# Two column tiles of 64 in place of four of 32 for the scores of the masked attention layers

## The chip, the cores and the metric
One core of one Trainium2 chip runs the whole program. The metric is the time of one execution on the device in microseconds, as the median of several runs.

## The reference
Eight batches of 56 tokens with 128 features go through four layers. Each layer is cross-attention to a context of 1500 keys with 16 heads of 8 features, and then a feed-forward part. Layers 1 and 2 mask the scores. Cut to what matters here (layer 2; layer 1 has a mask by batch, query and key, and layers 0 and 3 have none):

```python
energy = jnp.einsum('bhse,bhke->bhsk', qh, kh) * scale      # (8, 16, 56, 1500)
keep = padding_mask[:, None, None, :] & tri_mask[None, None, :, :]
energy = jnp.where(keep, energy, neg)
attn = jax.nn.softmax(energy, axis=-1)
out = jnp.einsum('bhsk,bhke->bhse', attn, vh)
```

## The kernel before
The kernel is written engine by engine, in a fixed order, with semaphores between the engines. A number `g` counts layer and batch together (g = 8 * layer + batch, 32 in all). For each `g` the keys are walked in 12 tiles of 125 keys (`kt`).

Scores are computed with the keys on the PSUM partitions and the 16 * 56 = 896 pairs of head and query on the columns. `kq` holds the keys as stationary operand: in each of four `quad`s (four heads each) the rows are the high half of the keys, the low half, and the high half again (3 x 32 rows), and a row of ones for the maxima. `qb` is the moving operand, the queries, high and low halves. In a masked layer (`g // B in MASKED`) 28 further rows follow: for one half of the queries (`part`, SH = 28 queries) the mask of the keys stands in `kq`, and a unit matrix in `qb`, so that the product adds the mask. So a masked layer has, for each quad, two passes of 4 heads x 28 queries = 112 columns over 125 rows, where an unmasked layer has one of 224 columns over 97 rows.

`by_columns` cuts each such product into column tiles: 32 keys at a time are the stationary operand, and their scores go to PSUM partitions 0, 32, 64 and 96. In a trace each matmul has two records, a LDWEIGHTS (the engine PEld) and a MATMUL (PE); an fp32 matmul has two such pairs. A masked key tile has 4 quads x 2 parts x 4 column tiles = 32 matmuls for its scores (64 instructions), an unmasked one 16.

Between the scores of one key tile and the next, TensorE does other work in the order of `aux_slots`: "S" items (scores of the fp16 high halves, `khi` and `qn`, 500 keys at a time, from which the row maxima of the next `g` are taken by VectorE at line 1369 or 1373), "K" and "V" items (projections of the context for `g + 2` and `g + 1`), "M" (the maxima turned into a row, line 827), "D" (denominators), "C" (counts of masked keys, layers 0 and 1 only), and `values` (line 866: the probabilities times V, fp32). The S, K, V, C and D items go through `by_columns` with tiles of 32, and the values (18 columns) and the maxima (1 column) are on tiles of 32 too. ScalarE takes the exponential of a key tile (line 1077) when its scores are complete. SyncE copies the keys into the rows of `kq` (`spread_keys`, after the scores of g - 2 are complete).

Of the kernel before, what the change touches and what calls it, by code (L numbers as in the profile page):

```python
# [34 lines left out]
SH = S // 2  # L35
# [243 lines left out]
def build(nc, a, out):  # L279
# [3 lines left out]
    with ExitStack() as ctx:  # L283
        def sb(name, shape, dt):
            return ctx.enter_context(nc.sbuf_tensor(name, shape, dt))
# [16 lines left out]
        qb = sb("qb", [P, 2, QUADS, HQ, S], F16)  # L302
# [162 lines left out]
        def keys_loaded(g):  # L465

            return 16 * 12 * (g // 2 + 1)

        def rows_loaded(g):

            return 32 * ((masks_before(g) + 1) // 2)
# [235 lines left out]
        def _(pe):  # L707
            mm = nc.tensor.matmul

            def by_columns(out_, weights_, moving, start=True, stop=True):  # L710

                cols = weights_.shape[1]
                for m in range(0, cols, 32):
                    n = min(32, cols - m)
                    last = mm(out_[m:m + n], weights_[:, m:m + n], moving, start=start, stop=stop)  # L715
                return last

# [72 lines left out]
            def side(item):  # L790
# [4 lines left out]
                if kind == "K":  # L795
                    if i == 0:
                        pe.wait_ge(ctx_in[g % 3], 16 * (g // 3 + 1))
                    last = by_columns(ps[:, bk, 0:KP], kvw[:, l, 0:D], ctxT[:, g % 3, i * KP:(i + 1) * KP])
                elif kind == "V":
                    for j in range(4):  # L800
                        kt = 4 * i + j
                        last = by_columns(ps[0:KK, bk, j * D:(j + 1) * D], ctxT[:, g % 3, kt * KK:(kt + 1) * KK],
                                          kvw[:, l, D:2 * D])
                elif kind == "S":
                    c, k = divmod(i, KS)
                    if i == 0:
                        if g % B == 0:
                            pe.wait_ge(first_qn_done, l + 1)
                        else:
                            pe.wait_ge(qn_done, l * (B - 1) + g % B)  # L810
                    q2 = qn[:, g % 2, :, :].rearrange("p h s -> p (h s)")
                    last = by_columns(ps[0:chunk(g), bk, 0:KP], q2[:, c * chunk(g):(c + 1) * chunk(g)],
                                      khi[:, g % 2, k * KP:(k + 1) * KP])
                elif kind == "D":
                    pe.wait_ge(oc_done, g + 1)
                    last = by_columns(ps[:, bk, 0:2 * S], perm, oc[:, :, :].rearrange("p r s -> p (r s)"))
                elif kind == "C":
                    pe.wait_ge(maskk_done, min(g, B) + 1)
                    for kt in range(KT):
                        of = ones_b[0:KK, :] if g < B else pad_k[0:KK, g - B, kt:kt + 1].broadcast_to([KK, P])  # L820
                        last = by_columns(ps[:, bk, 0:S], of, mask_k[0:KK, kt, :], start=kt == 0, stop=kt == KT - 1)
                else:
                    if i == 0:
                        pe.wait_ge(mx_done, g + 1)
                    w = chunk(g)
                    for j, c in enumerate(range(4 * i, min(4 * i + 4, chunks(g)))):
                        last = mm(ps[0:1, bk, j * w:(j + 1) * w], mx[0:w, g % 2, c:c + 1], id16[0:w, 0:w], start=True, stop=True)  # L827
                last.then_inc(aux_filled, 1)

            def scores(g, kt):  # L830

                n = g * KT + kt
                if kt == 0:
                    pe.wait_ge(kq_in[g % 2], keys_loaded(g))
                    if g // B in MASKED:
                        pe.wait_ge(hot_in, 32)
                        pe.wait_ge(rows_in[g % 2], rows_loaded(g))
                    pe.wait_ge(qb_done, g + 1)
                    pe.wait_ge(mrow_done, 2 * (g + 1))
                if n >= 2:  # L840
                    pe.wait_ge(exp_done, n - 1)
                masked = g // B in MASKED
                for quad in range(QUADS):
                    dst = ps[:, 2 * (kt % 2) + quad // 2, (quad % 2) * 224:(quad % 2 + 1) * 224]
                    keys = slice(kt * KK, kt * KK + P)
                    if masked:
                        for part in range(2):
                            of = slice(part * SH, (part + 1) * SH)
                            last = by_columns(dst.rearrange("p (h s) -> p h s", s=S)[:, :, of], kq[0:97 + SH, g % 2, part, quad, keys],
                                              qb[0:97 + SH, g % 2, quad, :, of])  # L850
                    else:
                        last = by_columns(dst, kq[0:97, g % 2, 0, quad, keys], qb[0:97, g % 2, quad, :, :].rearrange("p h s -> p (h s)"))
                last.then_inc(scores_done, 1)
# [18 lines left out]
            def attention(l):  # L872
                for g in range(l * B, (l + 1) * B):
                    if g % B == 0:
                        for item in head_items(g)[N_AUX:]:
                            side(item)
                        scores(g, 0)
                    for kt, slot in enumerate(aux_slots(g)):
                        for item in slot[BEFORE]:
                            side(item)  # L880
                        if kt + 1 < KT:
                            scores(g, kt + 1)
                        elif (g + 1) % B:
                            scores(g + 1, 0)
                        for item in slot[BETWEEN]:
                            side(item)
                        if kt or g % B:
                            values(g - (kt == 0), (kt - 1) % KT, 0)
                        for item in slot[HALFWAY]:
                            side(item)  # L890
                        if kt or g % B:
                            values(g - (kt == 0), (kt - 1) % KT, 1)
                    if g % B == B - 1:
                        values(g, KT - 1, 0)
                        values(g, KT - 1, 1)
                side(("D", (l + 1) * B - 1, 0))
# [7 lines left out]
            for ph in program_order():  # L904
                kind, n = ph
# [799 lines left out]
```

## Time and profile before
| | |
|---|---|
| median of 3 runs | 1252.5 us (1251.87 to 1257.52) |
| the profiled execution | 1251.46 us, span 1249.6 us |
| attention loops of layers 0, 1, 2, 3, cut to round numbers | 40 to 213, 373 to 606, 710 to 921, 1015 to 1170 us |
| mean granted clock of TensorE | 0.933 of 2.4 GHz |

The rows by stretch (groups 3 and 7 below) have, in this order: the stretch, its length, the busy time and the number of instructions of PE, PEld, DVE, ACT and POOL, the granted clock of TensorE as a share of 2.4 GHz, the busy share of the DMA engines, and GB/s.

The profile is that of one execution. PE is TensorE's matmuls and PEld its weight loads, DVE is VectorE, ACT is ScalarE. A record of a matmul runs from its start to a modelled end, and records overlap; where many passes follow each other, the distance between starts tells the rate. "issue" as the releaser of an idle time means that the engine waited for nothing that the profile shows.

### The profile page before, as it was taken

Reading aid. Unit: us, or ns where it says so; the run is one execution under the profiler, and the core shown is the slowest. Engines: PE = TensorE matmul, PEld = TensorE weight load, DVE = VectorE, ACT = ScalarE, POOL = GpSimd, SP = SyncE. Lnnn points to the kernel's source line nnn. Section 1 sums busy time; section 2 is a strip of 40 time slices with the busy share of each in tenths; the row PEclk is TensorE's granted clock in tenths of the full one; section 3 lists DMA queues with packets and bytes.
Section 4 is the critical chain, followed back from the end, with each engine's and each line's share of the span. In section 5 each row is a group of like instructions: output and inputs, shape, how many; then the busy total and the mean of one; then the engine's idle time right before and its main releaser. Section 6 shows DMA issues by size and latency. Waiting matters only on the chain.

```text
span 1249.6 us, 55084 instructions
## 1 busy us (share of the span) xinstructions
PE 1039.1 (83%) x24976; PEld 763.3 (61%) x24976; DVE 722.7 (58%) x1851; ACT 632.7 (51%) x852; POOL 228.8 (18%) x189
## 2 busy tenths in 40 slices
PE   6799997788968777777698688887767789999698
PEld 2577766476736655555476366666554557778567
DVE  7788773532267656663313676666538487777222
ACT  3576766233236555555232466665530267777432
POOL 5521210400031111101001522332010032120000
PEclk9899999768989999999698899999988799999789
DMA  6433347100132565556322246556530103332011
GB/s 189 128 100 101 92 114 168 41 1 34 66 103 62 142 141 139 129 131 141 95 68 99 54 102 156 130 133 141 120 99 0 52 27 96 96 90 53 2 51 42
DMA packets 45781, 116.50 MB, mean 93 GB/s; under 512 B 11039, under 2 KB 15100, under 8 KB 45420
## 3 DMA queue, kind: packets, MB, share of 16 engines
q1 hardware_dynamic: 45548, 112.98, 35.4%
q8 instruction: 197, 3.23, 1.1%
q14 instruction: 36, 0.29, 0.1%
HBM read 46.56 MB, written 0.23 MB: 37 GB/s over the span
## 4 chain that ended last, share of the span: by engine, by line
PE 67%; issue 16%; DVE 9%; ACT 4%; POOL 3%; DMA 1%; POOLq 0%; SPq 0%; ACTq 0%; DVEq 0%
PE ps L715 36%; PE ps L866 10%; PE ps L972 7%; PE ps L956 7%; DVE mx_part L1373 2%; DVE masked_scores L1369 1%; DVE klo L1352 1%; PE ps L827 1%; PE ps L928 1%; ACT probs L1077 1%; DVE big L1303 1%; PE ps L1004 1%; ACT big L1129 1%; PE ps L910 1%; POOL rstd L607 1%
## 5 line engine op out<-in xcount | busy, mean ns | idle before, releaser
L1077 ACT ACTIVATE probs<-ps 125x896 f32<-125x896 f32 x384 | 349.7, 918 | 240.7 <-PE ps L715 238.2
L1369 DVE CUSTOM_DVE_ANT_0 masked_scores<-ps,mask_q 112x500 bf16<-112x500 f32 x384 | 244.0, 674 | 133.6 <-PE ps L715 129.7
L715 PE MATMUL ps<-khi,qn 128*32 128x500 f16 (+1 forms) x2880 | 294.5, 387 | 25.5 <-issue 7.0
L866 PE MATMUL ps<-probs,v_aug 125*18 125x112 f32 x6144 | 297.3, 262 | 19.9 <-issue 19.0
L715 PE MATMUL ps<-qb,kq 125*32 125x112 f16 (+1 forms) x9216 | 246.9, 232 | 41.7 <-issue 33.8
L715 PEld LDWEIGHTS ps<-qb,kq 125*32 125x32 f16 (+1 forms) x9216 | 205.9, 99 | 76.2 <-issue 53.9
L1373 DVE TENSOR_REDUCE mx_part<-ps 128x1 f32<-128x500 f32 x336 | 211.0, 671 | 70.4 <-PE ps L715 69.6
L866 PEld LDWEIGHTS ps<-probs,v_aug 125*18 125x18 f32 x6144 | 190.1, 99 | 99.7 <-issue 76.1
L715 PEld LDWEIGHTS ps<-khi,qn 128*32 128x32 f16 (+1 forms) x2880 | 93.9, 96 | 69.3 <-issue 23.4
L715 PE MATMUL ps<-kvw,ctxT 128*32 128x128 f32 (+1 forms) x3072 | 109.8, 277 | 11.8 <-issue 9.7
L715 PE MATMUL ps<-ctxT,kvw 128*32 128x500 f32 (+1 forms) x776 | 105.7, 602 | 12.0 <-DMA xb<-in_xb 9.0
L695 POOL TENSOR_TENSOR qb<-big,m 96x896 f16<-96x896 f16 x32 | 53.7, 1678 | 261.1 <-PE ps L715 260.5
L715 PEld LDWEIGHTS ps<-kvw,ctxT 128*32 128x32 f32 (+1 forms) x3072 | 83.7, 110 | 24.5 <-issue 11.9
L1527 DVE SCALAR_TENSOR_TENSOR x<-ps,sm,x 112x128 f32<-112x128 f32 x84 | 23.6, 345 | 126.8 <-PE ps L972 126.8
L956 PE MATMUL ps<-yT,weights 128*128 128x448 f32 x192 | 84.8, 589 | 5.2 <-ACT probs L1157 5.2
L1352 DVE SCALAR_TENSOR_TENSOR klo<-ps,xb,khi 128x500 f16<-128x500 f32 x96 | 70.1, 732 | 16.1 <-ACT khi L1056 15.8
L1062 ACT ACTIVATE v_aug<-ps 125x512 f32<-125x512 f32 x96 | 58.1, 606 | 32.6 <-PE ps L715 32.5
L1056 ACT ACTIVATE khi<-ps,xb 128x500 f16<-128x500 f32 x96 | 65.0, 678 | 10.9 <-PE ps L715 9.2
L956 PEld LDWEIGHTS ps<-yT,weights 128*128 128x128 f32 x192 | 38.0, 209 | 39.0 <-issue 37.8
L614 POOL TENSOR_TENSOR o_all<-oc,rden 128x112 f32<-128x112 f32 x32 | 13.7, 429 | 240.3 <-DVE rden L1356 240.3
L607 POOL TENSOR_TENSOR rstd<-ve,mhalf 112x4 f32<-112x4 f32 x10 | 10.1, 1013 | 230.0 <-DVE ve L1557 229.9
L1157 ACT ACTIVATE big<-ps,b 128x448 f32<-128x448 f32 x48 | 26.5, 635 | 49.6 <-PE ps L956 49.6
(240 smaller groups left out, 1055.8 us busy)
## 6 DMA issues: line engine op xcount, KB each, us to landing
ctxT<-in_ctxT SPq DMA_DIRECT2D x32, 750.0 KB, 4.7
kq<-khi SPq DMA_DIRECT2D x128, 187.5 KB
weights<-in_moe SPq DMA_DIRECT2D x24, 512.0 KB, 3.3
kq<-khi SPq DMA_DIRECT2D x128, 93.8 KB
kq<-klo SPq DMA_DIRECT2D x64, 187.5 KB
kq<-mask_q SPq DMA_DIRECT2D x32, 328.1 KB
kq<-klo SPq DMA_DIRECT2D x64, 93.8 KB
xw<-in_xw SPq DMA_DIRECT2D x4, 448.0 KB, 4.3
```

Of the source, the lines that this page charges most:

```text
L695: nc.gpsimd.tensor_tensor(qb[0:96, g % 2, :, :, :], src, sel, ALU.mult).then_inc(qb_done, 1)
L715: last = mm(out_[m:m + n], weights_[:, m:m + n], moving, start=start, stop=stop)
L866: last = mm(ps[32 * j:32 * j + VW, BANK_PV, r * T:(r + 1) * T], v_aug[0:KK, g % 2, kt, t8, :], probs[0:KK, n % N_PROBS, t8 * T:(t8 + 1) * ...
L956: last = mm(ps[:, c, 0:TOK], weights[:, w:w + P], yT[:, :], start=True, stop=True)
L972: last = mm(dst, hT[:, c, t * T:(t + 1) * T], weights[:, w:w + D], start=c == 0, stop=c == FC - 1)
L1056: A(khi[:, g % 2, i * KP:(i + 1) * KP], ps[:, bk, 0:KP], ACT.Identity, bias=xb[:, g // B, 0:1]).then_inc(khi_done, 1)
L1062: A(dst, ps[0:KK, bk, :].rearrange("p (k c) -> p k c", c=16), ACT.Copy).then_inc(v_done, 1)
L1077: A(probs[0:KK, n % N_PROBS, :].rearrange("p (a c) -> p a c", a=2), ps[0:KK, 2 * k:2 * k + 2, 0:448], ACT.Exp).then_inc(exp_done, 1)
L1157: A((big0, big1)[e % 2][:, c, :], ps[:, c, 0:TOK], func, bias=b1[:, n, e, c:c + 1])\
L1352: STT(klo[:, g % 2, i * KP:(i + 1) * KP], ps[:, bk, 0:KP], xb[:, g // B, 0:1], khi[:, g % 2, i * KP:(i + 1) * KP], ALU.add, ALU.subtract). ...
L1369: V.tensor_tensor_reduce(out=masked_scores[:, i % 2, :], in0=ps[0:w, bk, 0:KP], in1=mask_q[:, g % 2, k * KP:(k + 1) * KP], scale=1.0, scal ...
L1373: V.reduce_max(mx_part[:, g % 2, c, k:k + 1], ps[:, bk, 0:KP], AX.X).then_inc(smax_done, 1)
```

## The change
`by_columns` takes a width, 32 where none is given, and the scores of the masked layers pass 64. Each product of quad and part is then cut into two column tiles of 64 keys, which write PSUM partitions 0 to 63 and 64 to 127, in place of four of 32. The operands, the 112 moving columns, the banks, the semaphores and all other work are the same. A masked key tile has 16 matmuls for its scores (32 instructions) in place of 32 (64). The instructions of the other engines and their order do not change.

```diff
-            def by_columns(out_, weights_, moving, start=True, stop=True):
+            def by_columns(out_, weights_, moving, start=True, stop=True, width=32):
 
                 cols = weights_.shape[1]
-                for m in range(0, cols, 32):
-                    n = min(32, cols - m)
+                for m in range(0, cols, width):
+                    n = min(width, cols - m)
                     last = mm(out_[m:m + n], weights_[:, m:m + n], moving, start=start, stop=stop)
                 return last
...
                             last = by_columns(dst.rearrange("p (h s) -> p h s", s=S)[:, :, of], kq[0:97 + SH, g % 2, part, quad, keys],
-                                              qb[0:97 + SH, g % 2, quad, :, of])
+                                              qb[0:97 + SH, g % 2, quad, :, of], width=64)
```

The order of TensorE's matmuls early in layer 1 (first key tiles of g = 8), before. `qb,kq` are the scores of a key tile, `khi,qn` an S item, `ctxT,kvw` a K item, `probs,v_aug` one half of the values; the first number of a shape is the width of the column tile:

```order
L715 MATMUL ps<-khi,qn 16x500
L715 MATMUL ps<-qb,kq 32x4x28 x32
L715 MATMUL ps<-ctxT,kvw 32x500 x4
L866 MATMUL ps<-probs,v_aug 18x112 x4
L715 MATMUL ps<-khi,qn 32x500 x3
L715 MATMUL ps<-khi,qn 16x500
L866 MATMUL ps<-probs,v_aug 18x112 x4
```

And the same place after the change:

```order
L715 MATMUL ps<-khi,qn 16x500
L715 MATMUL ps<-qb,kq 64x4x28 x16
L715 MATMUL ps<-ctxT,kvw 32x500 x4
L866 MATMUL ps<-probs,v_aug 18x112 x4
L715 MATMUL ps<-khi,qn 32x500 x3
L715 MATMUL ps<-khi,qn 16x500
L866 MATMUL ps<-probs,v_aug 18x112 x4
```

Nothing has moved; the scores alone are wider and half as many, and they stand between matmuls on tiles of 32 on both sides, in every key tile of the two layers.

## Rows read from the trace of the kernel before
**Rows 1.** The page, busy time, share of the span and instructions by engine:
```profile
PE 1039.1 (83%) x24976; PEld 763.3 (61%) x24976; DVE 722.7 (58%) x1851; ACT 632.7 (51%) x852; POOL 228.8 (18%) x189
```
**Rows 2.** Waits of TensorE by releaser: total, times, longest.
```profile
PE ps L715 <- issue: 60.3, 52, 3.2
PE ps L827 <- DVE mx L1376: 20.3, 20, 1.7
PE ps L866 <- issue: 19.0, 22, 1.8
```
**Rows 3.** Busy time by stretch: the attention loops of layers 0 to 3.
```profile
40.00:213.00 173.00, 163.66 (x4979) 122.68 (x4969) 124.38 (x218) 122.48 (x156) 36.73 (x29) 0.98 0.42 112
373.00:606.00 233.00, 179.66 (x6627) 138.35 (x6616) 135.07 (x399) 132.76 (x164) 30.85 (x29) 0.97 0.52 122
710.00:921.00 211.00, 172.92 (x6244) 131.94 (x6248) 133.17 (x389) 129.23 (x161) 54.80 (x40) 0.98 0.52 124
1015.00:1170.00 155.00, 151.04 (x4548) 117.46 (x4537) 112.98 (x195) 116.23 (x148) 26.22 (x27) 1.00 0.27 68
```
**Rows 4.** Waits of TensorE in 373 to 606 us, layer 1.
```profile
PE ps L715 <- issue: 34.6, 26, 3.2
PE ps L866 <- issue: 10.3, 9, 1.7
```
**Rows 5.** Waits of TensorE in 710 to 921 us, layer 2.
```profile
PE ps L715 <- issue: 23.3, 22, 2.2
PE ps L866 <- issue: 6.8, 9, 1.8
```
**Rows 6.** Timeline of TensorE, layer 1: start, length, what, idle before and releaser.
```profile
440.51 0.52 PE L715 MATMUL ps<-qb,kq 125*32 125x112 f16 x28
442.73 0.23 PE L715 MATMUL ps<-qb,kq 125*32 125x112 f16 x4 [1.69 <-issue]
```
**Rows 7.** Busy time from the end of one wait to the next, layer 1.
```profile
437.74:442.73 4.99, 3.29 (x129) 2.75 (x129) 3.22 (x9) 1.43 (x2) 0.00 (x0) 1.00 0.83 193
442.73:447.11 4.38, 3.26 (x127) 1.91 (x128) 2.06 (x6) 3.59 (x4) 0.00 (x0) 1.00 0.44 159
451.00:456.08 5.08, 3.12 (x126) 2.78 (x126) 1.97 (x6) 3.67 (x6) 1.96 (x2) 1.00 0.15 30
456.08:460.94 4.86, 3.17 (x127) 2.50 (x126) 3.10 (x10) 1.83 (x2) 1.36 (x1) 1.00 0.97 194
```
**Rows 8.** The page, DMA queues: packets, MB, share of 16 engines.
```profile
q8 instruction: 197, 3.23, 1.1%
```
**Rows 9.** Timeline of TensorE: a masked key tile without a wait; an S item.
```profile
820.06 0.60 PE L715 MATMUL ps<-qb,kq 125*32 125x112 f16 x32
820.45 1.08 PE L715 MATMUL ps<-kvw,ctxT 128*32 128x128 f32 x32
...
408.37 0.42 PE L715 MATMUL ps<-khi,qn 128*32 128x500 f16 x4
408.58 0.40 PE L866 MATMUL ps<-probs,v_aug 125*18 125x112 f32 x8
```
**Rows 10.** Timeline of TensorE: passes on one column tile, one after the other.
```profile
60.84 0.49 PE L827 MATMUL ps<-id,mx 128*1 128x128 f16 x6 [1.12 <-DVE mx L1376]
```
**Rows 11.** Groups by shape, weight loads: busy us, mean ns, idle before.
```profile
L972 PEld LDWEIGHTS ps<-weights,big 128*112 128x112 f32 x384 | 43.3, 177 | 3.5 <-issue 3.5
```
**Rows 12.** Timeline of TensorE at two switches between tiles of 32 and 128.
```profile
995.37 1.03 PE L715 MATMUL ps<-khi,qn 128*32 128x500 f16 x12 [0.50 <-DVE qn L1589]
996.33 0.30 PEld L928 LDWEIGHTS ps<-yT,xw 128*128 128x128 f32 x2 [0.41 <-issue]
...
22.57 0.92 PE L928 MATMUL ps<-yT,xw 128*128 128x448 f32 x2
22.94 0.92 PE L928 MATMUL ps<-yT,xw 128*128 128x448 f32 x2
23.79 0.12 PEld L715 LDWEIGHTS ps<-khi,qn 128*32 128x32 f16 x8 [0.65 <-issue]
```

## The prediction
> **What bounds the kernel now.** I read the page first. TensorE is busy for 83% of the span and no other engine for more than 58% [rows 1]. Then the waits by engine and line: TensorE's largest idle time carries the releaser "issue", which means that it waited for nothing the profile knows. It is 60.3 us before line 715 and 19.0 us before line 866; the largest wait for another engine is 20.3 us [rows 2].
>
> Where those 79 us lie, the busy times by stretch show [rows 3]: the four rows are the attention of layers 0, 1, 2 and 3. Layers 0 and 3 (not masked) leave TensorE idle for 173 - 163.66 = 9.3 us and 155 - 151.04 = 4.0 us. The masked layers 1 and 2 leave 53.3 and 38.1 us, of which "issue" is 34.6 + 10.3 = 44.9 us in 35 waits, and 23.3 + 6.8 = 30.1 us in 31 waits [rows 4, 5]. VectorE and ScalarE have slack in both (135 and 133 of 233 us).
>
> The timeline of layer 1 shows what such a wait looks like [rows 6]: 28 of the 32 passes of one key tile run, then TensorE stands still for 1.69 us, then the other 4 come. No semaphore stands between them. Counting TensorE's instructions (matmuls and weight loads) between the ends of such waits gives 129 + 129, 127 + 128, 126 + 126 and 127 + 126 [rows 7]: a wait comes every 252 to 258 instructions, wherever that falls in the program. The queue table names 197 packets of instructions with 3.23 MB [rows 8], 16.4 KB each; with the page's 2 x 24976 instructions of TensorE [rows 1] that is 65 bytes each, some 254 to a packet. So **TensorE waits for its own code**: one fetch brings about 255 instructions, and where TensorE is through them sooner than the next arrives, it stands. In the masked layers 255 instructions take 4.4 to 5.1 us from wait to wait, while the DMA rings are 15% to 97% busy [rows 7]. In layers 0 and 3 there are (4979 + 4969) / 255 = 39 fetches in 173 us and 35.6 in 155 us, one in 4.4 us, and almost no waits: TensorE needs as long for its 255 as the fetch does. A masked key tile has 64 instructions of scores against 32 in the others, for the same work, and these are the shortest in the program.
>
> **The change part by part.**
> *Removed:* 16 matmuls and 16 weight loads per key tile, in 2 layers x 8 batches x 12 = 192 key tiles: 6144 instructions, 24 fetches.
>
> *Streaming, by itself: nothing.* Warm, the 32 passes take 820.45 - 820.06 = 0.39 us [rows 9], 12 ns each: 112 columns at 2.4 GHz are 47 ns, and four column tiles share it. Sixteen passes, two at a time, take 8 x 0.049 = 0.39 us as well. No row shows two tiles of 64 at once. Lower bound 0.39; upper bound, one at a time, from the maxima's passes on a single tile, (0.49 - 0.22) / 5 = 0.054 us for 128 columns [rows 10], 0.047 us for 112: 0.75 us. I take 0.39, because four tiles of 32 do overlap. The wider load hides too: a load of 112 fp32 columns disappears behind each pass of line 972 (384 loads, 0.177 long each, overlap to 43.3 us, 0.113 per pass, with 3.5 us of idle time in all) [rows 11].
>
> The Trainium skill (TensorE: Matmul & The Clock Gate, "Wait — 56ns, not 53.3ns?") says that starts of matmuls never come closer than about 25 ns. By that 32 passes would be 0.80 us, 16 would be 0.40, and the change would give 192 x 0.40 = 77 us of streaming. The 12 ns per pass of rows 9 contradict it, and the sum does not use it.
>
> *Added: two switches of tile width per key tile.* All work around the masked scores stays on tiles of 32. Two switches stand free of other waits [rows 12]. Into the wide tile: twelve 32-wide passes of 500 columns end at 995.37 + 1.03 = 996.40; a record of them is 0.39 long, so the last four start at about 996.02 and stream until 996.23, since such a group takes 408.58 - 408.37 = 0.21 us [rows 9]. The 128-wide load goes out at 996.33, 0.10 later, and its pass starts with the next load, 0.11 later still (two loads, each 0.19 long, within 0.30). Out of it: the 128-wide passes start every 0.37 us (22.57, 22.94), the last at 23.32, and it streams until 23.69; the first 32-wide load goes out at 23.79, again 0.10 later, where in the flow loads run ahead of passes. Eight such loads, 0.10 long each, lie within 0.12, and the second four need the first four's passes started, so the first pass follows within 0.03. So a switch costs 0.10 of waiting plus an uncovered load: 0.13 us with loads of 32 or 64 columns. No row shows 32 to 64, so the bounds are 0 and the 0.21 of the 128-wide case; I take 0.13, since the waiting part is alike in both directions. Per key tile 0.26, in all 192 x 0.26 = 50 us of TensorE.
>
> The Trainium skill (TensorEngine Tiling (Array Packing), "Key Properties") speaks against this change: changing the tiling mode drains TensorE. The 0.10 us of rows 12 agrees; it gives no price.
>
> *The waits for code.* A wait costs its idle time and about 0.17 us of it that is booked as the tail of the last pass (a record runs 0.21, the next pass in the flow starts 0.05 later). Layer 1: 44.9 + 35 x 0.17 = 50.9 us; layer 2: 30.1 + 31 x 0.17 = 35.4 us. Without any, the two stretches would take 233 - 50.9 = 182.1 and 211 - 35.4 = 175.6 us; with the switches (96 x 0.26 = 25.0 each) 207.1 and 200.6. Are there still waits? Layer 1 has (6627 + 6616 - 3072) / 255 = 39.9 fetches left, layer 2 has 36.9: TensorE's own need becomes 5.2 and 5.4 us per fetch, over the 4.4 to 5.1 that one takes. What is left comes from dense stretches (the counts on line 821, the values) and slow fetches. I put it at one fetch in five, 15 of 77, by 0.6 us, an estimate from the spread of rows 7: 9 us. With TensorE no longer late, waits for others that it now hides show a little (those for the maxima are 20.3 us already [rows 2]): 3 us.
>
> *Sum.* 207.1 + 200.6 + 9 + 3 = 419.7 against 444.0: -24 us. The profiled execution took 1251.5 us (span 1249.6), 1.0 below the median of the runs, 1252.5. So 1227.2 profiled, **1228** as a median.
>
> *Moved:* nothing; the other engines' queues are the same. The key copies on SyncE's queue start when a batch's scores are done, so they come sooner and closer together.
>
> **The rivals.**
> *B, the switch costs nothing* between 32 and 64. For it: no row has this pair. Then TensorE needs 182.1 and 175.6 us, 4.6 and 4.8 per fetch, equal to a fetch, so about a quarter of the waits stays (22 us): 444 - 86.3 + 22 = -64: 1188.
> *C, a switch costs 0.21* as into the 128-wide load. 192 x 2 x 0.08 = 31 us more than mine, some of it in place of remaining waits (-5): about +2 us, 1253, no change.
> *D, slower: two tiles of 64 do not run side by side.* Then 0.75 - 0.39 = 0.36 us more for each of 192 key tiles, 69 us, less the 9 us of waits that no longer come: 1228 + 60 = 1288. The point from which it decides: all gain is gone when a key tile costs TensorE 86.3 / 192 = 0.45 us more than now, switches included. Against it: rows 9.
> *E, the idle time is not code*, or fewer instructions do not shorten it. Then only the switches count: +50 us, 1302. Against it: the steady 255. The Trainium skill (Runtime: NRT & Kernel Launch, "Instruction fetch mechanics") has blocks of 256 instructions, as the rows do, and calls the cost mostly hidden; that the rows do not show in layers 1 and 2.
> *F, half of the gain is lost to waits for VectorE and ScalarE* once TensorE is ahead: 1240.
>
> **How the numbers follow.** Mine 0.50 (by itself 1213 to 1241), B 0.15, C 0.13, D 0.10, E 0.04, F 0.08. The prediction is mine, 1228. The range takes in B, C and F, and leaves out D and E: 1186 to 1258. Under 0.5%, 6 us, this kernel's measurement can't tell from no change. Faster: mine, B, F and a little of C, 0.74. Same: most of C, 0.12. Slower: D and E, 0.14.
>
> **What would show it.** Right: the waits "issue" in layers 1 and 2 fall from 75 to about 10 us; instruction packets from 197 to 173; a key tile's scores still last about 0.39 us between first and last start, with a gap of 0.10 before their first load and before the first load behind them; the two stretches shorten by about 19 and 5 us. Layers 0 and 3 stay. Wrong: scores of 0.75 us (D); no gaps at the switches (B); waits that stay every 255 instructions (E, or a fetch that gets slower when the DMA traffic is denser); new waits before line 827 or line 715 for VectorE (F).

## The result, and the profile after

The changed kernel takes **1199.9 us** as a median (1189.2 to 1209.7) against 1252.2 for the kernel before on the same chip: ratio 0.959, 95% interval 0.946 to 0.972. Ratios, here and below, compare fast executions alone, while the medians include the few slow ones. Run again with more rounds beside the experiments below it took 1200.1 us, ratio 0.956 (0.953 to 0.960). The forecast was 1228: the direction and the mechanism held, and the gain, 52 us, was a little over twice the 24 forecast. The two profiled executions are 1251.46 and 1202.77 us, -48.7 us where the sum had -24.

The page after, busy time by engine and the queue of instructions, which answer to [rows 1, 8]:

```profile
PE 1062.4 (88%) x21904; PEld 740.6 (62%) x21904; DVE 722.8 (60%) x1851; ACT 635.0 (53%) x852; POOL 228.6 (19%) x189
...
q8 instruction: 173, 2.83, 1.0%
```

3072 matmuls and as many weight loads are gone, and 24 packets of code with them. The other engines do what they did. The waits of TensorE after (total, times, longest), which answer to [rows 2]:

```profile
PE ps L827 <- DVE mx L1376: 17.6, 20, 1.7
...
PE ps L866 <- issue: 7.5, 7, 2.9
PE ps L715 <- issue: 6.3, 11, 1.0
```

"issue" was 60.3 + 19.0 us and is 6.3 + 7.5. To compare the layers I cut each stretch at an operation that comes once per batch (VectorE's combination of the values, line 1397), from the first batch of a layer to its last, 7 of 8 batches or 84 key tiles. Busy time of those stretches, layers 1 and 2, before (columns as in [rows 3]):

```profile
401.21:606.44 205.23, 153.93 (x5729) 120.23 (x5720) 113.62 (x332) 114.75 (x142) 25.35 (x25) 0.98 0.57 134
738.30:921.93 183.63, 147.76 (x5393) 113.73 (x5384) 112.29 (x325) 111.71 (x140) 41.57 (x33) 0.99 0.58 137
```

And after:

```profile
403.14:576.94 173.80, 163.46 (x4438) 109.50 (x4432) 113.69 (x332) 115.93 (x142) 25.29 (x25) 0.98 0.68 158
712.01:875.39 163.38, 156.27 (x4102) 104.84 (x4096) 112.50 (x326) 113.14 (x140) 41.64 (x33) 1.00 0.66 153
```

Layer 1 is 31.4 us shorter and layer 2 is 20.3; layers 0 and 3, cut in the same way, went from 145.8 to 146.9 and from 132.6 to 132.3. The whole difference is in the masked layers, as forecast.

Two key tiles of layer 2 after, on TensorE's timeline, answer to [rows 9]:

```profile
757.91 0.58 PE L715 MATMUL ps<-qb,kq 125*64 125x112 f16 x16
758.42 0.39 PE L866 MATMUL ps<-probs,v_aug 125*18 125x112 f32 x8
758.63 0.40 PE L715 MATMUL ps<-khi,qn 128*32 128x500 f16 x4
758.84 0.38 PE L866 MATMUL ps<-probs,v_aug 125*18 125x112 f32 x8
759.03 0.40 PE L715 MATMUL ps<-khi,qn 128*32 128x500 f16 x4
759.36 0.58 PE L715 MATMUL ps<-qb,kq 125*64 125x112 f16 x16
```

The sixteen wide passes still start within 0.37 us (the median over both layers), so two tiles of 64 do run side by side. The switches can be read off too: from the start of the last S item to the first wide pass it is 759.36 - 759.03 = 0.33 us, where the S item streams for 0.21, and from the first wide pass to the values it is 758.42 - 757.91 = 0.51, where streaming is 0.39. That is 0.12 us each, 0.24 per key tile.

### The profile page after: what moved, and what is told of

Read it like the earlier page. It is cut to its first block, busy times and chain, and to the rows that moved or that the text cites. A ratio compares the mean times of both kernels' runs of the same rounds, so it can differ in the third digit from the quotient of the medians.

```text
span 1201.0 us, 48940 instructions
## 1 busy us (share of the span) xinstructions
PE 1062.4 (88%) x21904; PEld 740.6 (62%) x21904; DVE 722.8 (60%) x1851; ACT 635.0 (53%) x852; POOL 228.6 (19%) x189
## 4 chain that ended last, share of the span: by engine, by line
PE 73%; issue 11%; DVE 9%; ACT 4%; POOL 3%; DMA 0%; POOLq 0%; SPq 0%; ACTq 0%; DVEq 0%
PE ps L715 39%; PE ps L866 11%; PE ps L972 7%; PE ps L956 7%; DVE mx_part L1373 2%; PE ps L827 1%; DVE klo L1352 1%; DVE masked_scores L1369 1%; PE ps L928 1%; PE ps L1004 1%; DVE big L1303 1%; ACT big L1129 1%; PE ps L910 1%; ACT probs L1077 1%; PE ps L730 1%
## 5 line engine op out<-in xcount | busy, mean ns | idle before, releaser
L715 PE MATMUL ps<-khi,qn 128*32 128x500 f16 (+1 forms) x2880 | 285.4, 386 | 18.4 <-DVE mx_part L1369 5.1
L866 PE MATMUL ps<-probs,v_aug 125*18 125x112 f32 x6144 | 284.4, 261 | 8.4 <-issue 7.5
L715 PE MATMUL ps<-qb,kq 97*32 97x224 f16 (+1 forms) x6144 | 232.5, 240 | 12.9 <-ACT qb L1069 7.6
L866 PEld LDWEIGHTS ps<-probs,v_aug 125*18 125x18 f32 x6144 | 174.2, 99 | 95.4 <-issue 63.3
L715 PEld LDWEIGHTS ps<-qb,kq 97*32 97x32 f16 (+1 forms) x6144 | 174.9, 105 | 85.7 <-issue 61.5
L715 PEld LDWEIGHTS ps<-khi,qn 128*32 128x32 f16 (+1 forms) x2880 | 83.5, 95 | 57.1 <-DVE mx_part L1369 14.5
L715 PE MATMUL ps<-kvw,ctxT 128*32 128x128 f32 (+1 forms) x3072 | 104.0, 275 | 2.1 <-DVE mx_part L1369 0.8
L715 PEld LDWEIGHTS ps<-kvw,ctxT 128*32 128x32 f32 (+1 forms) x3072 | 79.8, 109 | 14.7 <-DVE mx_part L1373 5.5
L1352 DVE SCALAR_TENSOR_TENSOR klo<-ps,xb,khi 128x500 f16<-128x500 f32 x96 | 70.0, 732 | 15.9 <-ACT khi L1056 15.7
L1062 ACT ACTIVATE v_aug<-ps 125x512 f32<-125x512 f32 x96 | 58.1, 605 | 22.5 <-PE ps L715 17.6
## 6 DMA issues: line engine op xcount, KB each, us to landing
kq<-mask_q SPq DMA_DIRECT2D x32, 328.1 KB
```

Source lines behind the costliest of these rows:

```text
L866: last = mm(ps[32 * j:32 * j + VW, BANK_PV, r * T:(r + 1) * T], v_aug[0:KK, g % 2, kt, t8, :], probs[0:KK, n % N_PROBS, t8 * T:(t8 + 1) * ...
L1062: A(dst, ps[0:KK, bk, :].rearrange("p (k c) -> p k c", c=16), ACT.Copy).then_inc(v_done, 1)
L1352: STT(klo[:, g % 2, i * KP:(i + 1) * KP], ps[:, bk, 0:KP], xb[:, g // B, 0:1], khi[:, g % 2, i * KP:(i + 1) * KP], ALU.add, ALU.subtract). ...
```

## The experiments

A number for waits for code is used below that is finer than the page's idle time. In the two masked stretches of the kernel before, 73 distances between neighbouring starts of TensorE's instructions (matmuls and weight loads) are over 0.6 us, and 58 of them lie exactly 256 instructions, or a multiple of that, apart. So at every 256th instruction I took the largest distance between neighbouring starts (less 20 ns, and only where that was over 150 ns), and summed them over the two stretches. I call it the fetch gaps. What is left of the two stretches is TensorE's own time. It holds everything else: the work, the switches, waits for other engines, and what a lower granted clock costs (the stretches of layer 1 ran at 0.94 to 1.00, those of layer 2 at 0.96 to 1.00).

Medians of all runs, ratios to the kernel before run beside them. That kernel took 1247.1 to 1254.9 us beside the different sets, so two medians a few us apart are not a difference by themselves; the ratio is the fairer column:

| kernel | median us | ratio, 95% | packets of code | two stretches us | fetch gaps us | own time us |
|---|---|---|---|---|---|---|
| before | 1252.2 | | 197 | 388.9 | 93.9 | 295.0 |
| changed | 1199.9 | 0.959 (0.946 to 0.972) | 173 | 337.2 | 16.5 | 320.7 |
| changed, again | 1200.1 | 0.956 (0.953 to 0.960) | 173 | 335.2 | 15.9 | 319.3 |
| halves of 56 | 1256.2 | 1.006 (1.003 to 1.010) | 197 | 392.7 | 49.8 | 342.9 |
| quads 0, 1 wide | 1229.8 | 0.986 (0.981 to 0.991) | 185 | 365.6 | 37.5 | 328.1 |
| quads 0, 2 wide | 1241.5 | 0.992 (0.988 to 0.995) | 185 | 366.0 | 13.3 | 352.7 |
| all layers wide | 1222.6 | 0.980 (0.976 to 0.983) | 161 | 334.9 | 16.0 | 318.9 |
| before, few bytes | 1223.5 | 0.982 (0.978 to 0.987) | 197 | 359.8 | 67.7 | 292.1 |
| whole array | 1189.8 | 0.956 (0.952 to 0.959) | 161 | 321.4 | 1.5 | 319.9 |
| 64 around too | 1186.2 | 0.953 (0.948 to 0.957) | 161 | 321.9 | 3.8 | 318.1 |
| 128 around too | 1193.8 | 0.958 (0.954 to 0.962) | 143 | 327.3 | 2.5 | 324.8 |
| 16 passes of 32 | 1179.8 | 0.943 (0.938 to 0.948) | 173 | 326.3 | 31.3 | 295.0 |
| before, paced | 1254.2 | 1.003 (1.000 to 1.006) | 197 | 393.4 | 94.8 | 298.6 |
| 64 around, paced | 1186.5 | 0.948 (0.944 to 0.952) | 161 | 321.9 | 4.1 | 317.8 |

**Halves of 56: the instructions back, all else kept.**

```diff
                         for part in range(2):
-                            of = slice(part * SH, (part + 1) * SH)
-                            last = by_columns(dst.rearrange("p (h s) -> p h s", s=S)[:, :, of], kq[0:97 + SH, g % 2, part, quad, keys],
-                                              qb[0:97 + SH, g % 2, quad, :, of], width=64)
+                            for h in (0, 2):
+                                of = slice(part * SH, (part + 1) * SH)
+                                last = by_columns(dst.rearrange("p (h s) -> p h s", s=S)[:, h:h + 2, of],
+                                                  kq[0:97 + SH, g % 2, part, quad, keys],
+                                                  qb[0:97 + SH, g % 2, quad, h:h + 2, of], width=64)
```

> The change, with each pass of 112 columns of the masked scores cut in two of 56 (32 passes of 64-wide tiles per key tile). Streaming, tile widths and switches are those of the changed kernel; the instruction count is that of the kernel before (197 packets of code). Theory 'code': the waits for code come back, and they swallow most of the switches, since TensorE's need rises from 3.5 to 3.9 us per fetch and a fetch takes over 4.4: 1250 to 1265 us, at or a little above before. If the gain of the change came from the wider tiles and not from fewer fetches (rival E and its kin): about 1200, as the changed kernel. With switches almost free (B) it would be as before, 1250.

Measured 1256.2 us: the gain is gone once the instruction count is back, and rival E with it. The theory's number was met, but the experiment is less clean than I wrote. A timeline of it (layer 2):

```profile
860.40 0.70 PE L715 MATMUL ps<-qb,kq 125*64 125x56 f16 x32
861.04 0.39 PE L868 MATMUL ps<-probs,v_aug 125*18 125x112 f32 x8
```

The 32 half passes take 0.51 us from first to last start (median), not 0.37: 16 ns each. From the first pass to the next work it is 0.64 us here (861.04 - 860.40) and 0.51 in the changed kernel. So some 0.12 us per key tile, 23 us in all, is streaming that I had called equal, and the fetch gaps that came back, 49.8 - 16.5, are 33 us. Together they are the 56 us, of which only the 33 are waits for code.

**Quads 0 and 1, and quads 0 and 2: half of the instructions saved, with two and with four switches.**

```diff
-                                              qb[0:97 + SH, g % 2, quad, :, of], width=64)
+                                              qb[0:97 + SH, g % 2, quad, :, of], width=64 if quad < 2 else 32)
```

```diff
+                                              qb[0:97 + SH, g % 2, quad, :, of], width=64 if quad % 2 == 0 else 32)
```

> Width 64 for quads 0 and 1 of a masked key tile, 32 for quads 2 and 3: two switches per key tile as in the changed kernel, but only half of the instructions are saved (12 fetches). Theory 'code': TensorE needs about 4.4 us per fetch, on the edge of what a fetch takes, so part of the waits is back: 1215 to 1230. If the number of fetches does not matter: 1200.

> Width 64 for quads 0 and 2, 32 for 1 and 3: the same instruction count as with quads 0 and 1, but four switches per key tile in place of two, 384 more. Switch at 0.13 us as forecast: +50 us of TensorE, of which waits for code take back some 15: 30 to 38 us slower than quads 0 and 1. Switch at 0.11 (what the starts in the changed kernel's trace suggest): 25 to 32. Switch nearly free net (0.05, what would explain the whole surprise of 25 us): 5 to 15.

Measured 1229.8 us, as expected, and 1241.5. Half of the instructions give a third of the gain (0.014 of the time against 0.041 to 0.044), since the number of switches is that of the full change. The second pair of switches costs 11.8 us of the time. It would be wrong to read 0.03 us per switch from that. One key tile of each, first with two and then with four switches:

```profile
851.63 0.70 PE L715 MATMUL ps<-qb,kq 125*64 125x112 f16 x24
852.16 0.36 PE L866 MATMUL ps<-probs,v_aug 125*18 125x112 f32 x8
```

```profile
850.86 0.93 PE L715 MATMUL ps<-qb,kq 125*64 125x112 f16 x24
851.62 1.01 PE L715 MATMUL ps<-ctxT,kvw 128*32 128x500 f32 x8
```

From the first pass of the scores to the next work it is 0.53 us in one and 0.76 in the other; over all clean key tiles the medians differ by 0.236 us for two switches, 0.118 each. Across the two stretches own time rises by 24.6 us, and the fetch gaps fall by 24.2. Layer 1 is not a clean pair, though: the granted clock is 0.95 in it with two switches and 0.99 with four. Layer 2 has 1.00 in both: there own time rises by 15.5 us in 84 key tiles (158.0 to 173.5), 0.185 each, the fetch gaps fall by 11.1 (13.1 to 2.0), and 4.5 us remain. So most of the second pair of switches, not all, was paid out of waits for code. Here the expectation was read from the wrong end: the time alone fell into the range I had given to "nearly free".

**All layers wide: switches where nothing waits for code.**

```diff
-                        last = by_columns(dst, kq[0:97, g % 2, 0, quad, keys], qb[0:97, g % 2, quad, :, :].rearrange("p h s -> p (h s)"))
+                        last = by_columns(dst, kq[0:97, g % 2, 0, quad, keys], qb[0:97, g % 2, quad, :, :].rearrange("p h s -> p (h s)"), width=64)
```

> Width 64 for the scores of the layers without a mask too (8 passes of 224 columns in place of 16). There TensorE waits for code for only some 13 us in all, so a switch lies on the path: 192 x 2 x 0.13 = 50 us less 10 of waits that go: 1240; with 0.11 per switch 1232; with 0.05 per switch 1206 to 1210.

Measured 1222.6 us, between the numbers for 0.11 and 0.05 us per switch, and 22.7 slower than the changed kernel (26 to 29 by the ratios). The stretches of layers 0 and 3 in it:

```profile
65.72:219.74 154.02, 152.61 (x3710) 96.82 (x3702) 104.74 (x184) 108.71 (x137) 20.67 (x23) 1.00 0.41 105
...
996.46:1140.93 144.47, 143.58 (x3326) 92.10 (x3318) 96.12 (x163) 102.49 (x129) 20.52 (x23) 1.00 0.26 68
```

They are 7.1 and 12.2 us longer than in the changed kernel, with 5.8 us fewer fetch gaps: own time +25.1 us for 168 key tiles, 0.15 each, although the key tile itself shows 0.23 (0.81 us from the last S item to the next work in place of 0.58). So wider tiles do not pay where TensorE is not short of code, and 0.08 us of the price of a pair disappears there too. This was the first sign of what the last experiment then showed.

**Few bytes: is the fetch slow because of the key copies?** In the kernel before:

```diff
-                            sp.dma_start(dst, part.unsqueeze(1).broadcast_to([32, 2, KV])).then_inc(kq_in[g % 2], 16)
+                            n = KV if g < B + 2 else 32
+                            sp.dma_start(dst[:, :, 0:n], part[:, 0:n].unsqueeze(1).broadcast_to([32, 2, n])).then_inc(kq_in[g % 2], 16)
```

> The kernel before, but from the third masked batch on (g >= 10, to the last layer) each of the 12 key copies per batch moves 32 columns in place of 1500: it leaves the copying of the keys out (scores are computed from keys of earlier batches), and with it most of the DMA traffic of layers 1 to 3. Instructions, switches (none) and waits in code are those of before. The trace of before shows that a fetch of code begins 1.1 to 3.7 us after TensorE has crossed into its next block, takes about 1 us, and that its instructions run 1.3 us later. Theory 'the fetch stands behind the key copies in the DMA engines': the first part falls to 1.1 to 1.3, a block can come every 3.6 us, near the 3.3 that TensorE needs, and most of the 98 us of waits go: 1175 to 1200. Rival 'the fetch has its own fixed pace': nothing changes, 1240 to 1252.

This kernel leaves most of the key copying out, so it doesn't compute the reference. Measured 1223.5 us: half of what the theory asked for. The stretches of layers 1 and 2:

```profile
396.46:586.54 190.08, 151.11 (x5729) 117.05 (x5720) 113.51 (x332) 114.86 (x142) 25.32 (x25) 0.99 0.25 65
718.42:888.12 169.70, 145.48 (x5393) 112.16 (x5384) 112.09 (x325) 111.43 (x140) 41.55 (x33) 1.00 0.28 73
```

The DMA engines are less than half as busy as in before (0.25 and 0.28 against 0.57 and 0.58), and the fetch gaps fall by 26 us of 94. The instruction packets in layer 1 say why no more. A block is the 256 instructions of one packet, and the blocks counted here are those that a gap over 0.6 us follows. The packet with the next block started 2.2 us after TensorE had entered a block, and 2.0 us with few bytes (means; the medians are 2.3 and 1.5); from there it was 2.4 to 2.5 us to the first instruction of the next block in both. So the median block took 4.8 us, and 4.2 with few bytes, while TensorE was through its 256 instructions in 3.1 and 3.0. The copies lengthen a fetch, but without them it is still too slow for this density of instructions.

**Paced copies.** Both in the kernel before and in the fastest:

```diff
                 for quad in range(QUADS):
+                    if masked and quad and g % B != 1:
+                        sp.wait_ge(scores_done, KT * (g - 1) + 2 * quad)
```

> The kernel before, with the key copies of a masked batch spread out: quad 1, 2 and 3 wait on SyncE until 2, 4 and 6 key tiles of the next batch are scored (not for the second batch of a layer). The same bytes, in four bursts in place of one. Leaving most of the bytes away gave 24 us. If what hurts is the depth of the burst in front of a fetch, a good part of that comes: 1230 to 1240. If it is the share of time with any copy in flight: no change, 1245 to 1250. A batch whose keys arrive late would show a wait before line 715 for a DMA.

> The fastest so far (1186 us), with the same spreading of the key copies. Its waits for code in the masked layers are about 4 us, so nothing is left to win: 1182 to 1188.

Measured 1254.2 and 1186.5 us. The first is the case "no change", 4 us above the range that I gave it (ratio 1.003, 1.000 to 1.006); the second is as expected. To spread the same bytes in time does nothing for the fetches: the gaps are 94.8 us against 93.9.

**Whole array for the masked scores** (`width=128`).

> Masked scores on the whole array, one tile of 128, 8 passes of 112 columns per key tile: 16 instructions in place of 32. Streaming 8 x 0.047 = 0.38 us as before. Another 12 fetches fewer (161 packets), of whose waits some 16 us are left to win. The switches: with the longer load on the path (0.21 into the tile, 0.13 out, as rows 12 of before) 0.10 more per key tile, 20 us: 1205. If the load of 128 columns is as short as that of 64: 1188.

Measured 1189.8 us, beside the second of the two numbers. A key tile in it, and the group of the masked passes (busy, mean ns, idle before):

```profile
811.13 0.57 PE L715 MATMUL ps<-qb,kq 125*128 125x112 f16 x8
811.63 1.04 PE L715 MATMUL ps<-ctxT,kvw 128*32 128x500 f32 x8
```

```profile
L715 PE MATMUL ps<-qb,kq 125*128 125x112 f16 x1536 | 111.2, 216 | 5.5 <-ACT qb L1069 5.5
```

From the start of the last pass of an S item to the first wide pass the median is 0.307 us, and 0.305 with tiles of 64. The longer load costs nothing here, unlike in the fp32 case of [rows 12]. With 12 fetches fewer the fetch gaps of the masked layers are 1.5 us and no wait "issue" stands before the masked passes. Its masked stretches are 13.8 to 15.8 us shorter than those of the two traces of the changed kernel (321.4 against 335.2 and 337.2). Whether the whole kernel is faster the runs don't show: the medians are 10 us apart, but the ratios are the same, 0.956 (0.952 to 0.959 here, 0.953 to 0.960 for the changed kernel run again).

**64 and 128 around too: the neighbours of the scores on the same tiles.** S items ahead and K, V, D, C items behind take the same width, in the masked layers:

```diff
                         for item in slot[BEFORE]:
-                            side(item)
+                            side(item, 64 if l in MASKED else 32)
...
                         for item in slot[BETWEEN]:
-                            side(item)
+                            side(item, 64 if l in MASKED else 32)
```

> As the changed kernel, and in the masked layers the S items ahead of a key tile's scores and the K, V, D and C items behind them also on tiles of 64. The number of switches stays at two per key tile (they move to the values), streaming stays (two tiles of 64 for four of 32), and some 20 to 25 fetches fewer. Theory 'only fetches count': the waits left, 16 us in the masked layers, go to about 3: 1185 to 1190. If two tiles of 64 stream fp32 or 500 columns slower than four of 32: over 1200.

> The same with the whole array (one tile of 128) in place of 64. Fetches no longer count. Against the kernel with 64 only the switches change: with a longer load on the path plus 0.10 per key tile, 20 us, 1208; with equal switches the same time, 1187.

Measured 1186.2 us, as expected, and 1193.8, between the two numbers. Moving the switches to the values costs nothing, and the fetch gaps go. 1186.2 is the lowest median of the kernels that compute all of the reference. It can't be told from the whole array's 1189.8, and its interval (0.948 to 0.957) still overlaps the changed kernel's; only with paced copies, 0.944 to 0.952, is it clear of that. The version with 128 has 5.4 us more in the two stretches (327.3 against 321.9). Most of it lies in the neighbours: the last S item before the scores takes 0.255 us to the next start in place of 0.232 (102 times), a K item 0.993 in place of 0.944 (42 times), medians, 4.4 us together.

**16 passes of 32: the change without its price.** In the kernel before:

```diff
                     if masked:
-                        for part in range(2):
-                            of = slice(part * SH, (part + 1) * SH)
-                            last = by_columns(dst.rearrange("p (h s) -> p h s", s=S)[:, :, of], kq[0:97 + SH, g % 2, part, quad, keys],
-                                              qb[0:97 + SH, g % 2, quad, :, of])
+                        last = by_columns(dst, kq[0:97 + SH, g % 2, 0, quad, keys],
+                                          qb[0:97 + SH, g % 2, quad, :, :].rearrange("p h s -> p (h s)"))
```

> The kernel before, tiles of 32 everywhere, but each quad of a masked key tile is one product of 224 columns for both halves of the queries, with the mask rows of the first half: it leaves the second half's mask out (those queries get the mask of the others). So a masked key tile has 16 passes of 224 in place of 32 of 112: the changed kernel's number of instructions (173 packets) and the same streaming, and no switch. It is the change without its price. Against the changed kernel (1200 us) it tells what the two switches cost net, against before what the 24 fetches gave. If the waits for code were booked rightly in my forecast (86 us, of which some 22 stay, rival B) and the surprise lies in cheaper switches: 1185 to 1192. If the switches cost their 0.236 us per key tile in full, as the starts in the trace say, and the waits for code are what was booked too low: 1200 - 45 + about 12 for waits that come back: 1163 to 1172.

> The changed kernel once more, with more runs, since its first interval (0.946 to 0.972) is too wide to price the switches: the kernel with 16 passes of 32-wide tiles and no switch has 0.943. If the two switches cost their full 0.236 us per key tile, 45 us, this would be 0.979, which the first runs exclude. Net price of 0.10 to 0.15 us per key tile (20 to 29 us, the rest swallowed by waits for code that would come anyway and by the gaps between passes that a switch replaces): 1200 to 1208, ratio 0.959 to 0.966.

This kernel gives half of the queries the mask of the others, so it doesn't compute the reference. Measured 1179.8 us, between the two cases, and 1200.1 for the changed kernel, in the range given (its ratio, 0.956, is a little below that range). Fewer instructions alone give 69.5 us against the 1249.4 of before in these runs (0.943), and the switches take back 20 of them by the medians, 17 by the ratios (0.956 less 0.943; with the half widths 0.0034 and 0.0048 of the intervals, 9 to 24 us). Own time is the same 295.0 us as before the change, at nearly the same granted clock (0.97 and 1.00 in the two layers, 0.98 and 0.99 before): what TensorE has to do was not made less. This pair tells where the switches went. The same place of layer 2 (g = 19), first without switches:

```profile
745.35 0.63 PE L715 MATMUL ps<-qb,kq 125*32 125x224 f16 x16
...
746.54 0.63 PE L715 MATMUL ps<-qb,kq 125*32 125x224 f16 x16
...
748.00 0.57 PE L715 MATMUL ps<-qb,kq 125*32 125x224 f16 x16
748.39 1.07 PE L715 MATMUL ps<-kvw,ctxT 128*32 128x128 f32 x32
749.28 0.37 PE L864 MATMUL ps<-probs,v_aug 125*18 125x112 f32 x8
749.59 0.39 PE L715 MATMUL ps<-khi,qn 128*32 128x500 f16 x4
749.81 0.36 PE L864 MATMUL ps<-probs,v_aug 125*18 125x112 f32 x8
750.19 0.39 PE L715 MATMUL ps<-khi,qn 128*32 128x500 f16 x4
750.41 0.55 PE L715 MATMUL ps<-qb,kq 125*32 125x224 f16 x16
```

And in the changed kernel, the last of these key tiles:

```profile
761.03 0.58 PE L715 MATMUL ps<-qb,kq 125*64 125x112 f16 x16
761.54 1.08 PE L715 MATMUL ps<-kvw,ctxT 128*32 128x128 f32 x32
762.44 0.38 PE L866 MATMUL ps<-probs,v_aug 125*18 125x112 f32 x8
762.63 0.39 PE L715 MATMUL ps<-khi,qn 128*32 128x500 f16 x4
762.85 0.37 PE L866 MATMUL ps<-probs,v_aug 125*18 125x112 f32 x8
763.07 0.39 PE L715 MATMUL ps<-khi,qn 128*32 128x500 f16 x4
763.39 0.59 PE L715 MATMUL ps<-qb,kq 125*64 125x112 f16 x16
```

The first key tile takes 746.54 - 745.35 = 1.19 us without switches; the same one takes 759.36 - 757.91 = 1.45 with them (shown above): +0.26. The third takes 750.41 - 748.00 = 2.41 without and 763.39 - 761.03 = 2.36 with them: nothing. In the first listing values are followed by an S item after 0.31 and 0.38 us (749.28 to 749.59, 749.81 to 750.19), in the second after 0.19 and 0.22. Without switches TensorE comes too early there and stands for 0.12 and 0.16 us. In the rows of its matmuls none of it is booked as idle, since the record of the pass before, 0.37 long, covers it. The rows of its weight loads do book it, and name the engine. These are VectorE's maxima and TensorE's loads at that place, without switches (line 1367 in this kernel is 1369 in the others):

```profile
749.45 0.08 DVE L1367 DVE_READ_ACCUMULATOR2_ANT mx_part<- 112x1 f32 x1
749.59 0.10 PEld L715 LDWEIGHTS ps<-khi,qn 128*32 128x32 f16 x4 [0.19 <-DVE mx_part L1367]
...
750.05 0.08 DVE L1367 DVE_READ_ACCUMULATOR2_ANT mx_part<- 112x1 f32 x1
750.19 0.10 PEld L715 LDWEIGHTS ps<-khi,qn 128*32 128x32 f16 x4 [0.27 <-DVE mx_part L1367]
```

Both loads go out 0.06 us after VectorE has finished a row maximum. In the code an S item waits for this (`smax_done`) before it writes into a bank again. Such waits of the weight loads, over the stretch of layer 2 (total, times, longest):

```profile
PEld ps L715 <- DVE mx_part L1367: 6.1, 27, 0.3
PEld ps L715 <- ACT v_aug L1060: 1.1, 4, 0.3
```

Layer 1 has 27 more of the first kind, 6.0 us. For the changed kernel the same query lists none of the first kind in either stretch: the switch has taken their place. (The sums are idle time of the loads, which run ahead of the passes, so TensorE lost less than that.)

Taken over all batches of layer 2, from one exponential of ScalarE to the next (starts, medians in ns, by the number of the first key tile):

```
key tile            0     1     2     3     4     5     6     7     8     9    10    11
16 passes of 32  1197  1407  2377  1394  2041  2627  2040  2157  1712   982  2616  2075
changed          1453  1664  2364  1659  2304  2640  2304  2156  2091  1240  2349  2335
```

Seven of the twelve intervals are longer by 0.256 to 0.265 us (0, 1, 3, 4, 6, 9, 11) and number 8 by 0.38 (0.25 as the median over pairs of the same batch). Numbers 2, 5 and 7 do not change, and number 10, the one with the wait for the maxima (line 827), is shorter by 0.27. In layer 1 numbers 0 to 4, 6, 7, 9 and 11 do the same. The median is the forecast price, 0.26; the mean is 0.16.

## Why the prediction was right, and where it fell short

- **The bound: right.** TensorE waited for its own code. With the instructions back the time is back (1256; 33 of the 56 us are waits for code, the rest is slower streaming), and with fewer instructions alone it falls by 69.5 us while TensorE's own time stays at 295.0.
- **24 fetches fewer: right,** 197 to 173 packets.
- **Streaming, nothing: right.** 0.37 us from first to last start. Rival D is out.
- **The switch itself: right within 10%.** 0.13 us forecast, 0.118 measured from four against two switches in a key tile, 0.26 per key tile from the intervals above.
- **"Per key tile 0.26, in all 192 x 0.26 = 50 us of TensorE": this step failed.** It put all 192 pairs on the path. Own time in the two stretches rose by 320.7 - 295.0 = 25.7 us for 168 key tiles, 0.153 each, or 29 us for 192. Layer 2 against the kernel with 16 passes of 32, both at a granted clock of 1.00, gives 157.3 - 144.2 = 13.1 us for 84, 0.156 each. In four of twelve key tiles TensorE had a wait that the switch only took the place of: at the V items (2 and 5), at key tile 7, and at the maxima (10). At 2 and 7 it is the wait of an S item for VectorE's maxima, as the weight loads' rows show; at 5 the rows of both kernels have waits for ScalarE, which prepares the values' operand (line 1060 there, 1062 here), but only in some of the batches. I had asked what hides an edit that I cost at nothing, but not what already stands in the place of an edit that I cost in full. [Rows 2] named the wait for the maxima with 20.3 us in 20 times. The others do not show in the idle time of the matmuls, and in the kernel before they were mostly hidden behind the waits for code: in the two stretches the weight loads' rows have 16 waits for VectorE's maxima before line 715, against 54 in the kernel with 16 passes of 32, where the code comes in time more often.
- **The waits for code: right as a difference.** Forecast 86.3 down to 9, so -77. The fetch gaps of the two stretches fell by 77.4 (93.9 to 16.5), and those of the whole execution by 76.6 (112.1 to 35.5). Each end was booked some 9 us too low (95.6 and 17.6 in the attention loops of layers 1 and 2, all eight batches), since short waits are not idle time on the page, but the change of it came out.
- **+3 us of waits for others: wrong in sign.** The waits for the maxima fell from 20.3 to 17.6 us; the switches came in their place. Rival F's waits for VectorE do appear once the code comes in time, but in the kernel without switches.
- **Two slips in the rivals' sums,** on which nothing hangs: 31 - 24 - 5 = +2 us makes rival C 1254 or 1255, not 1253, and rival B's -64 is the difference to the 444 us, not the sum.

With the failed step at 29 in place of 50 and nothing for the waits for others, the sum is -77 + 29 = -48, against -48.7 measured. That this closes proves little, since own time is what is left when the fetch gaps are taken off. Two numbers stand apart from that bookkeeping: the mean of the table above, 0.16 us per key tile or 31 us for 192, and the 20 us (17 by the ratios) between the changed kernel and the one without switches, whose fetch gaps are 15 us larger. Rival B's time, 1188, is 12 us from the measured one and nearer than mine, 28 off, but for the wrong reason: the switch is not free. What stays open is what TensorE waits for at key tile 5, and whether the switch would cost its full 0.26 us at 2 and 7 with faster maxima: no run changed what stands before them.

The Trainium skill (Runtime: NRT & Kernel Launch, "Instruction fetch mechanics") calls the cost of a block boundary mostly hidden. That holds in layers 0 and 3 of this kernel (9.8 us of fetch gaps before), and not in the masked layers (93.9).

## What to carry to other kernels

When an engine's idle time has no releaser and returns after a fixed number of its instructions (256 here), count instructions: the work can stay the same, and 24 fetches fewer were worth 70 us here. A price that is read from two starts side by side is the price of an event, not of the kernel: before it is multiplied by the number of events, ask at each place in the loop whether the engine stands there anyway, also for times too short to appear as idle in the rows of the matmuls; the rows of the weight loads can name them. And when a tile width is changed for some of the work, try it for the neighbours as well, or the whole array at once: the number of switches stays and more instructions go. Here that took 13 to 16 us off the masked stretches, though in the ratios of the whole kernel it is hardly clear of the noise.

## What the runs showed of the hardware

- A switch between column tiles of 32 and 64 cost 0.118 us each (0.236 us for four against two in one key tile), and 0.256 to 0.265 us per pair from one key tile to the next where nothing else was waited for.
- The load of 128 columns in fp16 did not make the switch longer than that of 64 (0.307 against 0.305 us from the last S item to the first wide pass).
- On two tiles of 64, passes of 112 columns start every 25 ns (16 in 0.37 us) and passes of 56 columns every 16 ns (32 in 0.51 us): half the columns were not half the time. On four tiles of 32, passes of 112 columns start every 12 ns.
- From an instruction packet's start to the first instruction of its block it was 2.4 to 2.5 us (medians), with busy DMA engines and with quieter ones; what the traffic lengthened was the time until the packet started (a median of 1.5 us with few bytes, 2.3 with the copies).
